# Linear-attention kernel: each tile's context moved one tile later and placed directly behind the next tile's scores

## The diff under test

Context(t) is no longer computed inside the q projection but directly behind scores(t+1), a tile later, and mix(t) moves a tile later with it. The masked scores get two buffers, because tile t's are still unread when tile t+1's are written. The rotation of banks is renumbered to the new order. The input x keeps three buffers in place of four. VectorE, not an accumulating DMA, adds x to the last two tiles (before: to the last one), and their stores are issued in halves.

```diff
-XS = 4
+XS = 3
-def attended(t, ntl):
+def scored(t, ntl):          # same lists
 ...
     for t in range(LEAD, ntl):                       # bank rotation
+        # attend(t): score(t), then context(t - 1) if t > 0
-        todo = attended(t, ntl)
+        todo = scored(t, ntl)
         turn(("b", t), "z_done", t - LEAD + 2)
 ...
-            score(t - 1)
-            pair("k", "kh_done", t)
-            turn(("q", t, 0), "qh_done", 2 * t + 1)
-            context(t - 1)
-            turn(("q", t, 1), "qh_done", 2 * t + 2)
-            pair("v", "v_ev", t)
 ...
-                pair("y", "y_ev", t)
-                pair("w", "w_add", t - 1)
+        if t > LEAD:
+            attend(todo[0])
+        pair("k", "kh_done", t)
+        pair("q", "qh_done", t)
+        if t == LEAD:
+            score(0)
+        pair("v", "v_ev", t)
+        if len(todo) == 2:
+            pair("w", "w_add", todo[0] - 1)
+            attend(todo[1])
 ...
+        else:
+            pair("y", "y_ev", t)
+            if t > LEAD:
+                pair("w", "w_add", todo[-1] - 1)
 ...
-    sT = nc.alloc_sbuf_tensor("sT", [128, 2 * D], BF16)
+    sT = nc.alloc_sbuf_tensor("sT", [128, 4 * D], BF16)
 ...
+        for t in range(LEAD, NTL):                   # TensorE
+            todo = scored(t, NTL)
             beta_logits(t)
-            scores(t - 1)
+            if t > LEAD:
+                attend(todo[0])                      # scores(todo[0]); context(todo[0] - 1)
             project("k", Wk, t, 0)
             project("k", Wk, t, 1)
             project("q", Wq, t, 0)
-            context(t - 1)
             project("q", Wq, t, 1)
+            if t == LEAD:
+                scores(0)
             project("v", Wv, t, 0)
             project("v", Wv, t, 1)
+            if len(todo) == 2:
+                mix(todo[0] - 1)
+                attend(todo[1])
             if t == LAST:
                 break
             project("y", Wf, t, 0)
             project("y", Wf, t, 1)
-            mix(t - 1)
-        mix(LAST - 1)
-        scores(LAST)
+            if t > LEAD:
+                mix(todo[-1] - 1)
+        mix(LAST - 2)
+        attend(LAST)
         project("y", Wf, LAST, 0)
         project("y", Wf, LAST, 1)
         context(LAST)
+        mix(LAST - 1)
         mix(LAST)
 ...
             beta_of(t, (t % LEAD) * H, (t % LEAD + 1) * H)      # ScalarE
+            if t > LEAD:
+                ctx_evac(todo[0] - 1, 0)
+                ctx_evac(todo[0] - 1, 1)
+                spad_evac(todo[0] - 1)
             square(("k", t, 0), n)
 ...
-            ctx_evac(t - 1, 0)
-            ctx_evac(t - 1, 1)
-            spad_evac(t - 1)
 ...
+            if LEAD < t < NTL - 2:                   # VectorE, behind queries(t)
+                stats(t + 2)
+                shift(t + 2)
+            if len(todo) == 2:
+                mix(todo[0] - 1)
+                mask_scores(todo[1])
+            if t % CH == 1:
+                new_batch(t - 1)                     # clears the state, once context(t - 2) is done
             ffn(t, 0)
             ffn(t, 1)
             clip(t)
 ...
-            mix(t - 1)
+                mix(todo[-1] - 1)
 ...
-        mix(LAST - 1)
+        mix(LAST - 2)
         mask_scores(LAST)
+        add_x(LAST - 1)
         ffn(LAST, 0)
         ffn(LAST, 1)
         clip(LAST)
+        add_x(LAST)
+        mix(LAST - 1)
         mix(LAST)
 ...
-        for t in range(LAST):                        # GpSimd: x added by DMA
+        for t in range(LAST - 1):
```

More of the change, by code:

```diff
@@ L91, in context, with attend @@
             turn(("c", t, half), "ctx_ev", 2 * t + half + 1)
+    def attend(t):
+        score(t)
+        if t > 0:
+            context(t - 1)
     for t in range(LEAD, ntl):
-        todo = attended(t, ntl)
+        todo = scored(t, ntl)
         turn(("b", t), "z_done", t - LEAD + 2)
+        if t > LEAD:
+            attend(todo[0])
+        pair("k", "kh_done", t)
+        pair("q", "qh_done", t)
         if t == LEAD:
-            pair("k", "kh_done", t)
-            pair("q", "qh_done", t)
             score(0)
-            pair("v", "v_ev", t)
-            context(0)
-            pair("y", "y_ev", t)
[L103 to L106, removed]
-            turn(("q", t, 0), "qh_done", 2 * t + 1)
-            context(todo[0])
-            turn(("q", t, 1), "qh_done", 2 * t + 2)
[L110 to L113, removed]
-            pair("y", "y_ev", t)
-            pair("w", "w_add", todo[1])
-        else:
-            score(t - 1)
-            pair("k", "kh_done", t)
-            turn(("q", t, 0), "qh_done", 2 * t + 1)
-            context(t - 1)
-            turn(("q", t, 1), "qh_done", 2 * t + 2)
-            pair("v", "v_ev", t)
-            if t == ntl - 1:
-                pair("w", "w_add", t - 1)
-                score(t)
-                pair("y", "y_ev", t)
[L127 to L131, removed]
+        pair("v", "v_ev", t)
+        if len(todo) == 2:
+            pair("w", "w_add", todo[0] - 1)
+            attend(todo[1])
+        if t == ntl - 1:
+            pair("w", "w_add", t - 2)
+            attend(t)
+            pair("y", "y_ev", t)
+            context(t)
+            pair("w", "w_add", t - 1)
+            pair("w", "w_add", t)
+        else:
+            pair("y", "y_ev", t)
+            if t > LEAD:
+                pair("w", "w_add", todo[-1] - 1)
     return number, bank_of, before
@@ L398, in context @@
                         v0 = (t % KS) * D + p * 128 + 64 * h01
-                        s0 = (p // 4) * D + h01 * 512 + (p % 4) * 128
+                        s0 = (t % 2) * 2 * D + (p // 4) * D + h01 * 512 + (p % 4) * 128
                         ins = pe.matmul(into[half][rows, i * 128:(i + 1) * 128], vt[:, v0:v0 + 64],
@@ L411, in context, with attend @@
             ins.then_inc(state_full, 1)
+        def attend(t):
+            scores(t)
+            if t > 0:
+                context(t - 1)
         pe.wait_ge(ident_done, 1)
@@ L433, in pe_program @@
             project("q", Wq, t, 1)
[L434 to L448, removed]
+        for t in range(LEAD, NTL):
+            todo = scored(t, NTL)
             beta_logits(t)
-            scores(a)
+            if t > LEAD:
+                attend(todo[0])
             project("k", Wk, t, 0)
@@ L453, in pe_program @@
             project("q", Wq, t, 0)
-            context(a)
             project("q", Wq, t, 1)
+            if t == LEAD:
+                scores(0)
             project("v", Wv, t, 0)
             project("v", Wv, t, 1)
[L458 to L465, removed]
-            scores(t - 1)
-            project("k", Wk, t, 0)
-            project("k", Wk, t, 1)
-            project("q", Wq, t, 0)
-            context(t - 1)
-            project("q", Wq, t, 1)
-            project("v", Wv, t, 0)
-            project("v", Wv, t, 1)
+            if len(todo) == 2:
+                mix(todo[0] - 1)
+                attend(todo[1])
             if t == LAST:
@@ L637, in act_program @@
                 normalise(t + 2)
-        ctx_evac(LAST, 0)
-        ctx_evac(LAST, 1)
+            if len(todo) == 2:
+                ctx_evac(todo[1] - 1, 0)
+                ctx_evac(todo[1] - 1, 1)
+                spad_evac(todo[1] - 1)
+        for t in (LAST - 1, LAST):
+            ctx_evac(t, 0)
+            ctx_evac(t, 1)
+            if t < LAST:
+                spad_evac(t)
     def dve_program(v):
@@ L727, in mask_scores @@
                 v.wait_ge(bank_full, fill[key] + 1)
-                if i == 0 and t > 0:
-                    v.wait_ge(bank_full, fill[("c", t - 1, 1)] + 1)
-                v.tensor_tensor(sT[:, i * 512:(i + 1) * 512].rearrange("p (a c) -> p a c", c=TL),
+                if i == 0 and t > 1:
+                    v.wait_ge(bank_full, fill[("c", t - 2, 1)] + 1)
+                s0 = (t % 2) * 2 * D + i * 512
+                v.tensor_tensor(sT[:, s0:s0 + 512].rearrange("p (a c) -> p a c", c=TL),
                                 bank(key).rearrange("p (a c) -> p a c", c=TL),
@@ L733, in mask_scores, with new_batch @@
                                 ALU.mult).then_inc(frees["masked"], 1)
+        def new_batch(t):
+            if t == 0:
+                return
+            v.wait_ge(bank_full, fill[("c", t - 1, 1)] + 1)
+            v.memset(pS[:, :], 0.0).then_inc(state_zero, 1)
         def ffn(t, j):
@@ L753, in mix @@
                     v.wait_ge(clipped, t + 1)
-                    if t == LAST:
-                        v.wait_ge(x_in, 1)
+                    if t >= LAST - 1:
+                        v.wait_ge(x_in, t - LAST + 2)
                 v.tensor_tensor(o, o, bank(key), ALU.add).then_inc(frees["w_add"], 1)
@@ L811, in dve_program @@
             queries(t)
[L812 to L834, removed]
+        for t in range(LEAD, NTL):
+            todo = scored(t, NTL)
             logits(t)
-            mask_scores(a)
+            if t > LEAD:
+                mask_scores(todo[0])
```

(46 more changed lines are left out.)

## The computation

```python
xn = layernorm(x)                                    # x: 16 x 2048 x 1024, f32
q, k = l2norm(xn @ Wq), l2norm(xn @ Wk)              # 16 heads of 64
v, beta = xn @ Wv, sigmoid(xn @ Wb + bb)
scores = (q @ k.T) * beta * tril(ones)               # per head; no softmax
attn = (scores @ v) @ Wo
y = clip((xn @ sign(Wf).T) * scale + bias, -100, 100)
out = x + attn + y
```

## Where the time went without the edit

| what | value |
|---|---|
| time, median of 3 runs | 663.45 us (663.43 to 663.82) |
| profiled execution: its own time / span of its slowest core | 664.7 us / 663.1 us |
| spans of the 8 cores | 659.5 to 663.1 us, mean granted TensorE clock 0.987 to 0.994 |
| busy share of the span | PE 95%, DVE 66%, ACT 39%, POOL 8% |
| chain that ended last, by engine | PE 82%, DMA 7%, DVE 5%, issue 2%, ACT 2% |
| PE busy from 210 to 600 us | 390 of 390 us |
| one steady tile, scores to scores | 19.38 us (400.89 to 420.27) |
| idle of TensorE before the last mix, until ScalarE has read the last context | 1.09 us |

### One profiled run, no edit

One profiled execution on the slowest core, in us unless ns is written; L12 is line 12 of the kernel. 1 busy time (PEld: TensorE's weight loads), 2 busy tenths in 40 slices (PEclk: granted clock), 3 DMA queues, 4 the chain that ended last, 5 costly groups with the idle time before them and its releaser, 6 DMA issues.

```text
span 663.1 us, 14385 instructions; the slowest of 8 cores (659.5 to 663.1 us)
## 1 busy us (share of the span) xinstructions
PE 630.6 (95%) x4832; PEld 304.6 (46%) x4832; DVE 436.5 (66%) x820; ACT 255.7 (39%) x599; POOL 50.9 (8%) x78
## 2 busy tenths in 40 slices
PE   2769979999999999999999999999999999999996
PEld 1324434444444444444444444444444444444443
DVE  4258777667666766666677667667666666766565
ACT  2303433433334344443333444343444433344330
POOL 5060020001010000000000000000000000000000
PEclk9879998999999999999999999999999999999999
DMA  8999999574575665655655765666557566544434
GB/s 186 209 268 175 118 147 175 125 185 103 130 174 112 118 124 120 134 128 128 113 115 116 129 136 128 128 112 118 129 117 133 128 109 132 114 110 99 109 81 112
DMA packets 117382, 88.26 MB, mean 133 GB/s; under 512 B 99648, under 2 KB 99648, under 8 KB 117312
## 3 DMA queue, kind: packets, MB, share of 16 engines
q1 hardware_dynamic: 106800, 58.22, 39.4%
q0 software_dynamic: 10512, 29.14, 26.4%
HBM read 55.12 MB, written 16.78 MB: 108 GB/s over the span
## 4 chain that ended last, share of the span: by engine, by line
PE 82%; DMA 7%; DVE 5%; issue 2%; ACT 2%; POOL 1%; ACTq 0%; DVEq 0%; SPq 0%; POOLq 0%
PE pB L339 57%; PE pB L352 16%; DMA outt<-wfT 6%; PE pB L400 3%; PE pB L367 3%; PE pB L389 2%; DVE ssq L684 1%; PE pS L409 1%; DVE ssk L684 1%; DVE qh L697 1%; PE pB L331 1%; POOL Wv L893 1%; ACT sq L526 1%; DVE outt L741 1%; DMA qT<-qh 0%
## 5 line engine op out<-in xcount | busy, mean ns | idle before, releaser
L352 PE MATMUL pB<-Wo,ctxT 128*128 128x512 bf16 x512 | 115.7, 379 | 1.3 <-ACT ctxT L548 1.1
L339 PE MATMUL pB<-Wq,xnT 128*128 128x512 bf16 x488 | 114.8, 380 | 0.0
L339 PE MATMUL pB<-Wk,xnT 128*128 128x512 bf16 x488 | 110.3, 380 | 0.0
L339 PE MATMUL pB<-Wv,xnT 128*128 128x512 bf16 x472 | 108.2, 382 | 0.6 <-DVE qh L697 0.4
L339 PE MATMUL pB<-Wf,xnT 128*128 128x512 bf16 x472 | 106.7, 379 | 0.0
L526 ACT ACTIVATE sq<-pB 128x512 f32<-128x512 f32 x126 | 74.5, 597 | 69.6 <-PE pB L339 66.6
L730 DVE TENSOR_TENSOR sT<-pB,mask 128x512 bf16<-128x512 f32 x128 | 79.3, 682 | 0.8 <-PE pB L367 0.3
L352 PEld LDWEIGHTS pB<-Wo,ctxT 128*128 128x128 bf16 x512 | 49.8, 98 | 61.4 <-issue 1.9
L339 PEld LDWEIGHTS pB<-Wv,xnT 128*128 128x128 bf16 x472 | 46.2, 98 | 57.8 <-issue 3.3
L684 DVE TENSOR_REDUCE ssq<-sq 128x8 f32<-128x512 f32 x64 | 43.4, 684 | 43.3 <-ACT sq L526 42.9
L339 PEld LDWEIGHTS pB<-Wf,xnT 128*128 128x128 bf16 x472 | 45.7, 98 | 54.6
(11 more groups left out here) (83 smaller groups left out, 448.8 us busy)
## 6 DMA issues: line engine op xcount, KB each, us to landing
xf<-x SPq DMA_DIRECT2D x32, 512.0 KB, 5.1
outt<-x POOLq DMA_DIRECT2D x31, 512.0 KB, 7.1
out<-outt SPq DMA_DIRECT2D x31, 512.0 KB, 2.9
outt<-wfT POOLq DMA_DIRECT2D x8, 512.0 KB, 28.0
Wv<-wv POOLq DMA_DIRECT2D x8, 256.0 KB, 15.5
Wk<-wk POOLq DMA_DIRECT2D x8, 256.0 KB, 18.1
Wq<-wq POOLq DMA_DIRECT2D x8, 256.0 KB, 27.2
Wo<-wo POOLq DMA_DIRECT2D x8, 256.0 KB, 10.2
```

Source lines behind the costliest of these rows:

```text
L339: ins = pe.matmul(b, slot(xnT, t, XTS, di * 128, di * 128 + 128), W[:, di * D + j * 512:di * D + j * 512 + 512], start=(di == 0), stop=(di ...
L352: ins = pe.matmul(b, slot(ctxT, t, CS, c * 128, c * 128 + 128), Wo[:, p * D + j * 512:p * D + j * 512 + 512], start=(c == 0), stop=(c == P ...
```

## Expected

The prediction took TensorE to bound the steady part; 7.3 us of bank waits - 2.4 for the step - 1.1 at the end gave 3.8 us more, 667.2 us. It predicted 667.0 us, 8 times in 10 between 661.5 and 669.5.

## On the chip

New time over old: 1.0146, so slower.

| what | before | after |
|---|---|---|
| time, median | 663.63 us (663.43 to 664.58) | 673.26 us (672.57 to 674.38) |
| ratio | 1 | 1.0146, 95% interval 1.013 to 1.0162 |
| profiled execution: own time / span of its slowest core | 664.7 / 663.1 us | 673.6 / 672.1 us |
| busy share of the span: PE, DVE, ACT | 95%, 66%, 39% | 93%, 64%, 38% |
| one steady tile (mean of 23 tiles, every core) | 19.36 us | 19.53 us |

The kernel is slower by 9.6 us. The direction was forecast, the size was not: 667.0 us, at most 669.5. In some executions of these kernels one die runs at a lower granted clock and takes longer; all times here are of the others.

What follows compares the result with a forecast made beforehand.

Steps and rivals of the forecast that it cites:

- TensorE bounds the steady part: Steady tiles: TensorE busy without a gap from 210 to 600 us, 19.38 us a tile; only its gaps count.
- The context takes the bank of the last mix half: Each steady tile: context waits 0.27 us for VectorE to read that bank; 27 times, 7.3 us added.
- The step from full-array matmuls into the context: Each tile, between q matmuls and context: a 0.09 us gap that may vanish behind the scores; 27 tiles, 2.4 us saved.
- both terms: In 27 tiles: the context's bank wait adds 7.3 us, the vanished step into the context saves 2.4 us.
- At the edges the change helps: Catch-up and end of the kernel: catch-up called even, the end saves 1.09 us of idle time.
- the catch-up tiles, 5 to 7: Waits for q banks go (0.62 us in tile 7, some 0.3 in the others), mix read late; called even.
- The end saves 1.09 us: End of the kernel: the last context is read while another mix runs, saving 1.09 us of idle time.
- The way to the other side: Steady tiles: bank released before scores end, no wait; 2.4 + 1.1 + 1.2 us gained, 658.7 us; chance of faster 0.17.

## Afterwards

### Why the prediction was right in direction and wrong in size

The main cause of the measured loss is the order of the bank rotation: two waits of TensorE for banks that no longer come free in time. In each steady tile the context starts 0.27 us late, because it waits for VectorE's read of the last mix half. In tile 5 the k projection waits 2.3 us for VectorE's read of that tile's beta logits, and on seven of eight cores a lower clock behind the wait costs another 1.7 us. Computing the beta logits ahead of the mix, so that the context gets the bank of the first mix half, took 6.7 of the 9.6 us back. With that, and with tile 6's layernorm statistics moved behind VectorE's masking of tile 5's first scores, the kernel came to a ratio of 1.0016 (0.9997 to 1.0035) to the kernel before, from 1.0146.

- *TensorE bounds the steady part, and only gaps on it count.* Right. VectorE and ScalarE kept their busy time (433 and 256 us, before 437 and 256), and the time followed TensorE's gaps.
- *The context takes the bank of the last mix half and waits about 0.27 us for VectorE to read it, in 27 tiles, 7.3 us.* Right, in mechanism and size: 0.82 us from scores to context, where the scores themselves need 0.55, with the 0.15 us from VectorE's end to TensorE's start that the trace before had shown. The edit that gave the context another bank was worth 6.7 us.
- *The step from full-array matmuls into the context, 0.09 us, vanishes behind the scores.* Right: with the bank wait gone, a tile takes 19.28 us against 19.36 before. The net of both terms, +0.18 us a tile, is what 23 steady tiles show: 445.22 to 449.31 us.
- *At the edges the change helps; the catch-up tiles, 5 to 7, which attend two tiles each, are even.* This is the step that failed. The prediction set the waits for q's banks that would go (0.62 us in tile 7, some 0.3 in the others) against a later read of the mix. Before, only tile 7 had such a wait; tiles 5 and 6 had none. The waits for the mix came to 0.62 us in each of the three. Even so, tiles 6 and 7 together came out near even, 50.55 to 51.06 us. What the prediction did not do is follow the rotation past the context to the next result: the k projection takes the bank of the beta logits, and in tile 5 VectorE reads those only after 2.6 us of tile 6's statistics (109.05 to 111.67 us). With the statistics moved, the 2.3 us of waiting and the 1.7 us at half clock were gone, and tile 5 fell by 3.1 us (not by 4.0, because the second context's wait for the mix grew from 0.62 to 1.57). Tiles 4 to 7 cost 5.6 us where zero was forecast.
- *The end saves 1.09 us.* The wait that was to go went, but the end as a whole lost 0.4 us: the last transposed q came later (a wait of 1.37 in place of 0.56 us). VectorE scales the keys between its two sums of squares of q, before and after. Before, the context parted the two halves of q, and the second sum still had to wait 0.35 us for ScalarE once the keys were done. Now the second half comes directly behind the first, and the sum starts only when VectorE is through with the keys: it ends 2.5 us behind the q matmuls in place of 1.7 (649.02 against 646.49 us; before, 643.94 against 642.23). That reading was not tested by a run of its own.
- *The way to the other side: the bank is released before the scores end, and no wait arises.* It did not happen in any tile from 8 to 30, on any core; the tile is 19.53 us on all of them.

The sum had 3.8 us, from 4.9 in the tiles and -1.1 at the edges. The tiles were right within a microsecond (4.1 us in the 23 steady ones); the edges were +5.4 (5.6 + 0.4 - 0.6 before tile 4), and they decide the miss.

The Trainium skill, "Perfetto Trace Analysis", section Optimization Strategy, says that the same gap repeating on the engine that should be saturated can mean that there is too little PSUM for the next tile. The trace agrees in part: 0.2 us in every steady tile was a wait for a PSUM bank, but it went with the same seven banks, once the context got another one of them; their order was at fault, not their number.

### What to carry to other kernels

In a strict rotation of buffers, a change of order changes who waits for whom for every result behind it. Write the rotation out over the seam of two tiles and name, for each result, the buffer it takes and the reader that frees it; do it again for every tile whose order differs (the first, the catch-up, the last), since one such wait, with the lower clock behind it, cost 4.0 us here, as much as the net 0.18 us of some twenty steady tiles. A result whose bank is read by an engine that works through a long list first is to be placed by that engine's program, not by TensorE's.

### What the runs showed of the hardware

- A wait of 2.33 us on TensorE cost another 1.7 us by a lower clock: the granted clock fell from 1.00 to 0.50 after 3 us with 0.67 us of matmuls, on seven of eight cores. On core 1 the same wait, with the same 0.67 us of matmuls in 3 us, left the clock at 1.00, and tile 5 took 27.92 us in place of 29.56. What made the difference no run shows. The Trainium skill, "TensorE: Matmul & The Clock Gate", Part 1, describes two states of the clock, full and half, set by how busy the array has been; the trace agrees on the two levels, with 1.00 and 0.50.
- From VectorE's end of reading a bank to TensorE's first matmul into it: 0.15 us, before and after the change (175.51 to 175.66, 423.17 to 423.32 us).
- Going from full-array matmuls to those on parts of the array cost 0.09 us in both places measured: eight q matmuls and the step into the context took 1.82 us before, where half of 16 is 1.73; with the beta logits ahead of the mix, 16 mix matmuls and the step into the scores take 3.54 us (453.92 to 457.46) in place of 3.45. From scores to context no such step shows (457.46 to 458.01, 0.55 us).
